# A transformer and recurrent stack: the last layer's tokens placed in fixed regions per expert and scattered block by block

## The diff under test

Each expert gets a region of 2,048 rows in DRAM, room for all tokens, so a row number is the expert's base plus the count ahead, and a block's tokens can be placed and scattered once the blocks before it are counted. Logits, choice, prefix, row numbers and scatters go block by block. The regions (19,328 rows instead of 2,944) are cleared during the recurrence instead of behind it. The 23 tiles are now fetched one by one, each from an address that SyncE holds in a register. The weights' high and low parts for experts 0 and 1 (and the high part of 2) are made in the last steps of the recurrence, those for 3 to 7 between the blocks' routing. The `keep_clock` matmuls between the logits are gone. The last block of results is read back, turned and added in two halves.

```diff
@@ -76,7 +76,8 @@
...
 F_ROW = 2 * F0
-X1_LOADS = (0, 1, 3, 7, 12, 17, NT1)
+CAP = (TOKENS + P - 1) // P * P
+XS_ROWS = E1 * CAP + NT1 * P
@@ -96,8 +97,8 @@
...
     y_dram = nc.dram_tensor("y_scratch", (PAIRS + NT * P, D), F32, kind="Internal").ap()
-    xs_dram = nc.dram_tensor("x1_scratch", (NT1 * P, XR), F32, kind="Internal").ap()
-    y1_dram = nc.dram_tensor("y1_scratch", (TOKENS + NT1 * P, D), F32, kind="Internal").ap()
+    xs_dram = nc.dram_tensor("x1_scratch", (XS_ROWS, XR), F32, kind="Internal").ap()
+    y1_dram = nc.dram_tensor("y1_scratch", (TOKENS + XS_ROWS, D), F32, kind="Internal").ap()
@@ -291,10 +292,10 @@
...
         ID = D
-        PADS = NT1
+        PADS = XS_ROWS // P
         xs_words = xs.rearrange("p t n -> p (t n)")
-        blank = xs_words[:, 0:ID]
-        pad_ids = xs_words[:, ID:ID + PADS * (XR - ID)].bitcast(I32).rearrange("p (u n) -> p u n", u=PADS)
+        blank = xs_words[:, 0:XR]
+        pad_ids = xs_words[:, XR:XR + 2 * PADS].bitcast(I32).rearrange("p (u n) -> p u n", u=PADS)
@@ -1379,8 +1381,17 @@
...
                 sp.dma_start(f_raw[:, half, :], f_in[half].rearrange("e p n -> p e n")).then_inc(sg("f_in"), 16)
+            sp.wait_ge(sg("numbers"), NUMBERS + 2)
+            rows = xs_dram.rearrange("(u p) n -> p u n", p=P)
+            sp.dma_start(rows, blank.rearrange("p (u n) -> p u n", u=1).broadcast_to([P, PADS, XR])
+                         ).then_inc(sg("xs_clear"), 16)
+            sp.wait_ge(sg("xs_clear"), 16)
+            sp.dma_start(rows[:, :, ID:ID + 2].bitcast(I32), pad_ids).then_inc(sg("xs_clear"), 16)
...
         def rec_pool(pool):
+            pool.wait_ge(sg("routed"), NBLK + 1)
+            pool.memset(blank, 0.0).then_inc(sg("numbers"), 1)
+            pool.iota(pad_ids, [[P, PADS], [0, 2]], base=TOKENS, channel_multiplier=1).then_inc(sg("numbers"), 1)
             normed(pool, "ln3", 1)
@@ -1418,7 +1429,8 @@
...
-        LOW_FIRST, LOW_AHEAD = 1, 7
+        LOW_FIRST = 3
+        LOW_BEHIND = {0: (3,), 1: (4, 5), 2: (6, 7), 3: ()}
@@ -1578,9 +1590,11 @@
...
                                    ).then_inc(sg("f_high"), 1)
-                if isinstance(t, int) and t == SEQ + 1:
                     act.wait_ge(sg("f_in"), 32)
                     f_high(act, 0)
+                if isinstance(t, int) and t == SEQ + 1:
+                    f_high(act, 1)
+                    f_high(act, 2)
                 if isinstance(t, int) and t in (SEQ + 2, SEQ + 3):
@@ -1677,8 +1691,10 @@
...
                     store_low(1, n1 - 1, v)
-                if isinstance(t, int) and t == SEQ + 2:
+                if isinstance(t, int) and t == SEQ:
                     dve.tensor_tensor(centre1, ident, mean_mat[:, :], ALU.subtract).then_inc(sg("centre1"), 1)
+                if isinstance(t, int) and t in (SEQ + 1, SEQ + 2):
+                    f_low(dve, t - SEQ - 1)
                 if isinstance(t, int) and t in (SEQ + 3, SEQ + 4):
@@ -1705,50 +1721,57 @@
...
-        ROWS1_BANK = (5, 6, 2, 3)
-        PREFIX1, EXPERT1 = bank[4], bank[0]
+        ROWS1_BANK = FC_BANK
+        COUNT_BANK = (7, 4, 5, 6)
+        LOGITS1 = [bank[b][0:SEQ, 0:QUARTER * E1] for b in COUNT_BANK]
+        PREFIX1 = [bank[b][0:SEQ, 2 * QUARTER * E1:(3 * QUARTER + (b == COUNT_BANK[-1])) * E1] for b in COUNT_BANK]
+        EXPERT1 = bank[7]
         EW1 = TILES * E1
...
         y1_banks = [bank[b][:, 0:2 * D].rearrange("p (s d) -> p s d", s=2) for b in (4, 5)]
-        OUT1_BANK = (6, 7, 0, 1)
+        OUT1_BANK, LAST_BANK = (6, 7, 0, 1), 2
         TURN_AHEAD1, DOWN_LAG1 = 2, 2
-        x1_load = [next(g for g in range(len(X1_LOADS) - 1) if i < X1_LOADS[g + 1]) for i in range(NT1)]
+
+        def fetched1(i):
+            return 16 * (W_FETCHES[i % EARLY] + 2 + i // EARLY)
+
+        WHOLE_ROWS, HALVES = slice(0, QUARTER), (slice(0, QUARTER // 2), slice(QUARTER // 2, QUARTER))
+        READ_BACK = [[(WHOLE_ROWS, f"y1_in{j}", 16)] for j in range(NBLK - 1)]
+        READ_BACK += [[(HALVES[0], f"y1_in{NBLK - 1}", 16), (HALVES[1], f"fetched{NT1 % EARLY}", fetched1(NT1))]]
...
         def last_sp(sp):
-            sp.wait_ge(sg("numbers"), NUMBERS + 2)
-            rows = xs_dram.rearrange("(u p) n -> p u n", p=P)
-            sp.dma_start(rows[:, :, 0:ID], blank.rearrange("p (u n) -> p u n", u=1).broadcast_to([P, PADS, ID])
-                         ).then_inc(sg("xs_clear"), 16)
-            sp.dma_start(rows[:, :, ID:XR].bitcast(I32), pad_ids).then_inc(sg("xs_clear"), 16)
+            sp.wait_ge(sg("route_dve"), AFTER["expert1"])
+            row_of = [nc.values_load(expert1_at[0:1, 2, i:i + 1], engines=(mybir.EngineType.SP,), min_val=0,
+                                     max_val=XS_ROWS - P,
+                                     skip_runtime_bounds_check_because="rows of an expert's tiles, or of the rest's")
+                      for i in range(NT1)]
             sp.wait_ge(sg("x1_out"), 16 * TILES)
-            for g in range(len(X1_LOADS) - 1):
-                i, n = X1_LOADS[g], X1_LOADS[g + 1] - X1_LOADS[g]
-                sp.dma_start(xs[:, i:i + n, :], xs_dram[i * P:(i + n) * P, :].rearrange("(u p) n -> p u n", p=P)
-                             ).then_inc(sg(f"fetched{g}"), 16)
+            for i in range(NT1):
+                if i >= EARLY:
+                    sp.wait_ge(sg(f"fetched{i % EARLY}"), fetched1(i - EARLY))
+                sp.dma_start(xs[:, i, :], xs_dram[bass.ds(row_of[i], P), :]).then_inc(sg(f"fetched{i % EARLY}"), 16)
             sp.wait_ge(sg("y1_out"), 16 * NT1)
             for j in range(NBLK):
-                sp.dma_start(y1[:, j * QUARTER:(j + 1) * QUARTER, :],
-                             y1_dram[j * BLK:(j + 1) * BLK, :].rearrange("(p t) d -> p t d", p=SEQ)
-                             ).then_inc(sg(f"y1_in{j}"), 16)
+                rows = y1_dram[j * BLK:(j + 1) * BLK, :].rearrange("(p t) d -> p t d", p=SEQ)
+                for part, name, value in READ_BACK[j]:
+                    sp.dma_start(y1[:, j * QUARTER + part.start:j * QUARTER + part.stop, :], rows[:, part]
+                                 ).then_inc(sg(name), 16)
             for j in range(NBLK):
-                sp.wait_ge(sg("final"), j + 1)
+                sp.wait_ge(sg("final"), j + 1 if j < NBLK - 1 else NBLK + 1)
                 sp.dma_start(blk(out, j), st_blocks[j]).then_inc(sg("out"), 16)
...
             pool.wait_ge(sg("centred"), NORM["ln4"] + NBLK)
-            pool.memset(blank, 0.0).then_inc(sg("numbers"), 1)
-            pool.iota(pad_ids, [[P, PADS], [0, XR - ID]], base=TOKENS, channel_multiplier=1
-                      ).then_inc(sg("numbers"), 1)
             pool.iota(xrow[:, :, ID:XR].bitcast(I32), [[SEQ, TILES], [0, XR - ID]], base=0, channel_multiplier=1
...
             pool.wait_ge(sg("numbers"), NUMBERS + 4)
-            pool.wait_ge(sg("route_dve"), AFTER["slot"])
             for t in range(TILES):
                 if t % QUARTER == 0:
+                    pool.wait_ge(sg("route_dve"), AFTER["slot"] + 2 * (t // QUARTER))
                     pool.wait_ge(sg("x16_low"), NBLK + t // QUARTER + 1)
@@ -1777,38 +1800,45 @@
...
             pe.wait_ge(sg("fg_in"), 48)
-            for t in range(TILES):
-                normed(pe, "ln4", t * NBLK // TILES + 1)
-                mm = pe.matmul(bank[7][0:SEQ, t * E1:(t + 1) * E1], xn[:, t * SEQ:(t + 1) * SEQ], fg_w,
-                               start=True, stop=True)
-                if t % 2 == 1 and t < TILES - 2:
-                    keep_clock(pe, bank[6], 1)
-            mm.then_inc(sg("f_logits"), 1)
+            def logits_of(j):
+                normed(pe, "ln4", j + 1)
+                for u in range(QUARTER):
+                    t = j * QUARTER + u
+                    mm = pe.matmul(LOGITS1[j][:, u * E1:(u + 1) * E1], xn[:, t * SEQ:(t + 1) * SEQ], fg_w,
+                                   start=True, stop=True, skip_group_check=True)
+                mm.then_inc(sg("f_logits"), 1)
+
             def rows_of(j):
...
-            rows_of(0)
-            rows_of(1)
-            pe.wait_ge(sg("route_dve"), AFTER["taken1"])
-            pe.matmul(PREFIX1[0:SEQ, 0:EW1 + E1], const16[0:SEQ, K_BEFORE:K_BEFORE + SEQ], taken1, start=True, stop=False,
-                      skip_group_check=True)
-            for t in range(TILES):
-                mm = pe.matmul(PREFIX1[0:SEQ, (t + 1) * E1:EW1 + E1], const16[0:SEQ, K_ALL:K_ALL + SEQ],
-                               taken1[:, t * E1:(t + 1) * E1].rearrange("p (z e) -> p z e", z=1).broadcast_to(
-                                   [SEQ, TILES - t, E1]), start=False, stop=t == TILES - 1, skip_group_check=True)
-            mm.then_inc(sg("route_pe"), 1)
-            rows_of(2)
-            rows_of(3)
+            def prefix_of(j):
+                pe.wait_ge(sg("route_dve"), AFTER["taken1"] + 2 * j)
+                tiles = QUARTER + (j == NBLK - 1)
+                first, out = j * QUARTER, PREFIX1[j]
```

(112 more changed lines are left out.)

## What the kernel has to compute

```python
# h: tokens of width D = 128; E = 8 experts, hidden width H = 256
def _L1_ffn_ref(x, W1, b1, W2, b2, Wg, bg):
    xf = x.reshape(Bs * Ns, Ds)
    logits = xf @ Wg + bg
    idx = jnp.argmax(logits, axis=-1)
    out = jnp.zeros_like(xf)
    for e in range(num_experts):
        h = jax.nn.relu(xf @ W1[e] + b1[e])
        y = h @ W2[e] + b2[e]
        out = jnp.where((idx == e)[:, None], y, out)
    return out.reshape(Bs, Ns, Ds)

h = h + _L1_attn_ref(_layernorm(h, axis=-1), ...)   # the recurrence
h = h + _L1_ffn_ref(_layernorm(h, axis=-1), ...)    # the last layer
```

## The kernel as it stood

| | |
|---|---|
| median of 3 runs | 1011.02 us (1008.2 to 1014.7) |
| profiled execution, its time | 1013.91 us |
| profiled execution, its span | 1012.1 us |
| mean granted clock of TensorE | 0.912 |
| TensorE busy | 856.2 us (85%) |
| VectorE busy | 752.9 us (74%) |
| ScalarE busy | 520.8 us (51%) |
| GpSimd busy | 361.8 us (36%) |

### Its profile

One profiled execution on the slowest core, in us unless ns is written; L12 is line 12 of the kernel. 1 busy time (PEld: TensorE's weight loads), 2 busy tenths in 40 slices (PEclk: granted clock), 3 DMA queues, 4 the chain that ended last, 5 costly groups with the idle time before them and its releaser, 6 DMA issues.

```text
span 1012.1 us, 44652 instructions
## 1 busy us (share of the span) xinstructions
PE 856.2 (85%) x17239; PEld 684.0 (68%) x17239; DVE 752.9 (74%) x3032; ACT 520.8 (51%) x1605; POOL 361.8 (36%) x565
## 2 busy tenths in 40 slices
PE   4567777736899999984799999999999999998595
PEld 2246554513566666662699999999999999985253
DVE  4447897698777766677688888888888888887244
ACT  0445766603666666653355555555555555556073
POOL 0306665565667777750011111111111111100644
PEclk9767998656999999995899999999999999999597
DMA  7700002320122222315200000000000000002133
GB/s 234 291 32 1 1 1 94 129 67 27 42 75 77 77 79 74 78 40 168 91 4 0 0 0 0 0 0 0 0 0 0 0 0 0 0 2 64 41 96 114
DMA packets 30137, 50.64 MB, mean 50 GB/s; under 512 B 7969, under 2 KB 19161, under 8 KB 30074
## 3 DMA queue, kind: packets, MB, share of 16 engines
q1 hardware_dynamic: 23578, 36.95, 11.4%
q0 software_dynamic: 6496, 12.84, 4.8%
HBM read 38.40 MB, written 11.38 MB: 49 GB/s over the span
## 4 chain that ended last, share of the span: by engine, by line
PE 40%; DVE 4%; POOL 4%; issue 2%; DMA 1%; ACT 1%; DVEq 0%; POOLq 0%; SPq 0%
PE quad L1456 20%; PE bank L1456 17%; POOL y_scratch L1759 2%; POOL x_scratch L1753 1%; PE quad L1471 1%; PE bank L1471 1%; DVE post L1616 0%; ACT post L1567 0%; DVE post L1655 0%; DVE post L1881 0%; PE bank L1444 0%; DVE post L1630 0%; DVE post L1624 0%; DVE post L1644 0%; DMA post<-x_scratch 0%
## 5 line engine op out<-in xcount | busy, mean ns | idle before, releaser
L1456 PE MATMUL quad<-post,area 128*128 128x32 f16 (+1 forms) x7520 | 236.8, 182 | 3.2 <-DVE post L1661 2.1
L1456 PEld LDWEIGHTS quad<-post,area 128*128 128x128 f16 x7520 | 216.7, 96 | 17.4 <-DVE post L1661 7.4
L1456 PE MATMUL bank<-post,area 128*128 128x32 f16 (+1 forms) x6260 | 193.1, 180 | 4.9 <-DVE post L1661 3.3
L1456 PEld LDWEIGHTS bank<-post,area 128*128 128x128 f16 x6260 | 176.0, 96 | 17.8 <-DVE post L1661 3.9
L1409 POOL COPY post<-post 128x32 f32 (+1 forms) x126 | 28.6, 227 | 341.2 <-DVE post L1661 341.2
L1553 ACT ACTIVATE post<-post 128x96 f32<-128x96 f32 x252 | 71.4, 283 | 131.6 <-DVE post L1616 131.6
L1616 DVE TENSOR_REDUCE post<-bank 128x96 f32<-128x192 f32 x378 | 99.5, 263 | 3.4 <-PE bank L1456 2.0
L1616 DVE TENSOR_REDUCE post<-quad 128x96 f32<-128x192 f32 x378 | 99.6, 264 | 2.9 <-PE quad L1456 2.6
L885 POOL DMA_INDIRECT y_scratch<-area x78 | 76.9, 986 | 43.0 <-DVE area L1272 23.8
L1567 ACT ACTIVATE post<-post 128x32 f32<-128x32 f32 x252 | 57.8, 229 | 64.3 <-DVE post L1630 64.3
L880 POOL DMA_INDIRECT area<-x_scratch,area x78 | 78.2, 1002 | 28.1 <-issue 22.5
(11 more groups left out here) (328 smaller groups left out, 1756.9 us busy)
## 6 DMA issues: line engine op xcount, KB each, us to landing
w0s<-in_w SPq DMA_DIRECT2D x12, 768.0 KB
area<-in_rec SPq DMA_DIRECT2D x7, 640.0 KB
post<-y_scratch SPq DMA_DIRECT2D x8, 504.0 KB
area<-in_w SPq DMA_DIRECT2D x4, 768.0 KB
area<-in_f SPq DMA_DIRECT2D x2, 1024.0 KB, 7.5
area<-in_patches SPq DMA_DIRECT2D x1, 1488.4 KB
x_scratch<-post SPq DMA_DIRECT2D x1, 1472.0 KB, 7.2
area<-in_taps SPq DMA_DIRECT2D x1, 1350.0 KB
```

The source lines that it names most:

```text
L1456: mm = pe.matmul(at[0][:, at[1] + out.start:at[1] + out.stop], rec_w[:, w, s, m * P:(m + 1) * P], operand, start=False, stop=False, skip_g ...
```

## Expected

The change was to act on the last 80 us, one chain through routing, scatters, fetches and results, with 23 result scatters at 1.27 us bounding its later stage. Sum: 1011.0 - 2.5 + 0.5, about 1009 us, range 1004 to 1015.

## On the chip

New time over old: 1.028, so slower.

The changed kernel takes 1041.31 us (median of 9 runs) where the kernel before takes 1012.91 us: ratio 1.028, 95% interval 1.0257 to 1.0303, so some 28 us slower. Repeated in another comparison it came to 1.0265 (1.0215 to 1.0316). The profiled execution took 1037.03 us, its span is 1035.2 us.

The account below looks back on a forecast made before the run.

Parts of the forecast that it names:

- The clear is hidden behind 480 us of recurrence in which the DMA engines idle.: During the recurrence: clearing 10.5 MB was to be hidden while the DMA engines idle, adding nothing to the sum.
- The 44 matmuls run from about 952 to 964, past the landing; the gain is about 2.5 us.: Before the expert tiles: TensorE's clock-keeping matmuls wait for late expert numbers, outlast the fetches' landing and limit the gain to 2.5 us.
- Token scatters 6.7 us earlier: Behind the last normalisation: block 0 needs only its own routing, so scatters start near 935 instead of 941.72, 6.7 us earlier.
- Read-back in halves brings nothing: At the kernel's end: nothing much gained, since VectorE's three back-to-back additions (3.02 us), not the landing, set that end.
- Weight remainders in the last recurrent steps cost 0.5 us: In the last recurrent steps: making weight remainders there may cost 0.5 us, added to the sum.
- The strongest way to slower was 23 single fetches of 1.8 us each: SyncE's register-addressed fetches outlast 1.27 us result scatters and become the bound: 12 us more, 1021 us; over 1% slower: 0.08.

## Review

### Why the prediction was wrong

The forecast was 1009 us (1004 to 1015); the kernel took 1041.31, and 28 us more than before. The main cause is the clear of the enlarged scratch in DRAM, two transfers at the start of the recurrence: by the trace the recurrence grew by them from 412.3 to 433.1 us, 20.8 of the 28 us. The first, the clear of the rows, costs 11.6 of it. With the second inside the recurrence loop in both kernels, moving the first there as well took the time from 1035.1 to 1026.1 us. The second, 19,328 small writes, costs 9.4 us, and written later in the recurrence it still cost 6.5 to 7.7. The second cause is the start of the expert tiles, 6.7 us later measured from the last normalisation; with 8 instead of 44 clock-keeping matmuls that stretch shrank by 8.8 us, and, with both transfers in the loop, the time fell from 1026.1 to 1017.3 us.

- **"The clear is hidden behind 480 us of recurrence in which the DMA engines idle."** This step failed, and with it most of the sum. The DMA engines were idle indeed (in the kernel before a share of 0.00 from 520 us on) and the 80 us of clearing delay no data of the recurrence, which lasts 412 us and not 480. But the transfer of 19,328 rows of 544 bytes fell into the straight-line steps ahead of the loop, where TensorE goes through a block of 256 instructions in 3.7 to 4.0 us. Beside the transfer the blocks came 6.7 us apart, about 3.0 us lost on each: 10 to 12 us in all. Inside the loop, where the traces have no instruction packet from 560 to 890 us, the same transfer at 281 GB/s left each iteration at 13.3 us. That late code is the mechanism rests on four things that fit: the stalls exactly 256 instructions apart, the 16,384-byte packets beside them, no stall at the same instructions of the kernel before, and the run with the transfer inside the loop. The pad numbers, 19,328 writes of 8 bytes, only 151 KB, cost 9.4 us more, all of it on iterations of the loop; written later in the loop they cost 6.5 to 7.7 us, and written twice 22.7. The clear of the rows is 19,328 writes as well, of 544 bytes, and cost nothing in the loop, so neither the bytes, nor the number of writes, nor the DMA engines' idle time tells this price. By which path small writes hold up the engines is open: while they ran in the loop from 683 to 709 us, no instruction packet moved, single instructions took about as long as undisturbed (a reduction of VectorE 358 ns against 357, a matmul of 32 columns 178 against 177), and the time went into the waits between engines. No run wrote the numbers in another form or at a slower pace (in the run with both in the loop the 8-byte writes were over in 25.6 us, those of the rows took 46.2), so size and pace aren't told apart.
- **"The 44 matmuls run from about 952 to 964, past the landing; the gain is about 2.5 us."** The place of the bottleneck was right, its terms were mis-sized. The matmuls were to start 21.1 us behind the normalisation (21.0 in the kernel before) and started 29.3 us behind it. Some 2 us of that are the row numbers of the last block, ready 17.1 us behind it where 15.1 were expected; VectorE had waited 0.8 and 1.35 us for the prefix matmuls of the last two blocks. The rest are the 23 register loads, 8.6 us (0.37 us each) where room for about 2 was left. Before, they (begun from 942.64 to 950.78 us) hid in the 9.97 us in which TensorE waited for GpSimd's scatters. So a shift that was to be a gain became a loss of 6.7 us; with 8 matmuls the first result scatter came 2.0 us earlier than in the kernel before, near the gain forecast.
- **Token scatters 6.7 us earlier.** Right: 10.8 us behind the normalisation became 3.9, 7.0 us earlier. None of it reached the end as long as TensorE stood behind loads and matmuls.
- **Read-back in halves brings nothing.** Right: last result scatter to end 12.7 us before and after; the three additions of VectorE (3.00 us) still run back to back, and one more follows.
- **Weight remainders in the last recurrent steps cost 0.5 us.** Right: from the loop's last jump to the last normalisation 27.8 us became 28.3.
- **The strongest way to slower was 23 single fetches of 1.8 us each.** Not what happened, and the 1.8 us were an assumption that no run shows: SyncE issued all 23 in 11.8 us, 0.5 us each, and GpSimd needed 28.4 us from the first to the last result scatter, 28.3 before. With both transfers in the loop and 8 matmuls the kernel was level with the kernel before (ratio 1.0006, 0.9984 to 1.0028), so no further large cost is hidden.

### What to carry to other kernels

Work moved under a long stage isn't free because its queue idles there (here it cost 20.8 us): ask what else travels by DMA in that stage, instruction packets above all (16,384 bytes every 3.4 to 3.9 us ahead of the loop, none from 560 to 890 us inside it), and measure a large transfer where the engines run inside a loop as well: here the rows cost 11.6 us ahead of it and nothing inside. Don't size such a transfer by its bytes: 151 KB in writes of 8 bytes cost 6.5 to 7.7 us inside the loop, 10.5 MB in rows of 544 nothing. When a wait disappears, list what was hidden in it (here the register loads, 8.6 us), since it now stands on the path, and re-size the filler work that was matched to the old wait. Compare runs that were timed beside each other: across two comparisons the same pair of causes came out up to 6 us apart.

### What the runs showed of the hardware

- A DMA of 10.5 MB in rows of 544 bytes at 281 GB/s beside a recurrence loop with TensorE busy for 19.96 of 20.00 us cost it nothing (13.3 us per iteration with and without), but beside straight-line code it delayed TensorE by 3.0 us per 256 instructions (6.7 to 6.8 us instead of 3.7 to 4.0).
- 151 KB in writes of 8 bytes, over in 24 to 29 us, cost 6.3 to 9.4 us in six traces; two copies in a row cost 22.7. Single instructions took about as long as without them (358 ns against 357, 178 against 177), the waits between engines grew (one group of VectorE waited 2.0 us for TensorE in 26 us, 0.0 without the writes). Beside these delays the granted clock was lower too: in the changed kernel 0.79 and 0.83 over two windows of 40 us instead of 0.91 and 1.00.
- 23 register loads in a row from SBUF took 8.6 us on TensorE's queue (0.37 us each) and didn't show as busy time, only as idle time with "issue" as its releaser (8.58 us in the changed kernel).
